# Adding the experts' second-pass outputs in DRAM by accumulating transfers

## The diff under test

The second pass evicts with a plain copy, as the first does. Instead of SyncE's reload and store, GpSimd issues a transfer that adds `ys` to the rows of `y_scr` in DRAM. Its place in GpSimd's order is behind the weight requests of the next pair; the last two steps' adds stand behind three loads of `wv_s`. DVE waits for all adds before the value stage.

```diff
-                def reload_y(i):
-                    t = i % NT
-                    e.wait_ge(s_ye, 2 * (i - 1))
-                    for nh in range(2):
-                        j = 2 * t + nh
-                        e.wait_ge(s_yst[j % 3], 16 * (j // 3 + 1))
-                        e.dma_start(out=yl[i % 2][:, nh * 512:(nh + 1) * 512],
-                                    in_=y_scr[nh][t * 128:(t + 1) * 128, :]).then_inc(s_yl[i % 2], 16)
@@ SyncE
-                    store_y(i)
-                    if NT <= i + 2 < NSTEP:
-                        reload_y(i + 2)
+                    if i < NT:
+                        store_y(i)
@@ GpSimd
+                def add_y(i):
+
+                    t = i - NT
+                    for nh in range(2):
+                        j, j0 = 2 * i + nh, 2 * t + nh
+                        e.wait_ge(s_yst[j0 % 3], 16 * (j0 // 3 + 1))
+                        e.wait_ge(s_ye, j + 1)
+                        e.dma_start(out=y_scr[nh][t * 128:(t + 1) * 128, :], in_=ys[j % 3],
+                                    accum_op=ALU.add).then_inc(s_yad[j % 3], 16)
@@
                 for w in range(NPAIR):
                     ask_ahead(w)
+                    for i in (2 * w - 2, 2 * w - 1):
+                        if i >= NT:
+                            add_y(i)
                 e.wait_ge(s_hm, 8 * NPAIR)
                 for p in range(3):
                     e.dma_start(out=wv_s[p], in_=wv_p[p]).then_inc(s_wv[p], 16)
+                add_y(NSTEP - 2)
+                add_y(NSTEP - 1)
                 e.wait_ge(s_ym, NSTEP)
                 e.dma_start(out=bo_r[0:1, :], in_=bo_h[:, :]).then_inc(m_bo, 16)
                 for i in range(3):
-                    e.wait_ge(s_yst[i], 16 * (2 * NSTEP // 3))
+                    e.wait_ge(s_yad[i], 16 * (2 * NT // 3))
@@ VectorE
                 def evict_y(i):
                     e.wait_ge(s_ym, i + 1)
-                    if i >= NT:
-                        e.wait_ge(s_yl[i % 2], 32 * ((i - NT) // 2 + 1))
                     for nh in range(2):
                         j = 2 * i + nh
-                        if j >= 3:
+                        if 3 <= j < 2 * NT + 3:
                             e.wait_ge(s_yst[j % 3], 16 * (j // 3))
+                        elif j >= 3:
+                            e.wait_ge(s_yad[j % 3], 16 * ((j - 2 * NT) // 3))
                         p = yk[2 * (i % 2) + nh][:]
-                        if i < NT:
-                            e.tensor_copy(ys[j % 3], p).then_inc(s_ye, 1)
-                        else:
-                            e.tensor_add(ys[j % 3], yl[i % 2][:, nh * 512:(nh + 1) * 512],
-                                         p).then_inc(s_ye, 1)
+                        e.tensor_copy(ys[j % 3], p).then_inc(s_ye, 1)
@@
                 diagonals(0)
+                for i in range(3):
+                    e.wait_ge(s_yad[i], 16 * (2 * NT // 3))
```

More of the change, by code:

```diff
@@ L320, in build_program @@
         s_yst = [sem(f"y_stored{i}") for i in range(3)]
-        s_yl = [sem("y_reloaded0"), sem("y_reloaded1")]
+        s_yad = [sem(f"y_added{i}") for i in range(3)]
         s_sco = sem("scores_scaled")
```

## The program it belongs to

```python
xn = _layernorm(x)                                   # x: (2, 8192, 1024)
s = attention(xn)          # per token: 4 heads attend to each other, then @ Wo
# mixture of experts, E=8, DFF=4096, the best 2 of 8 for each token
h = silu(einsum('btd,efd->btef', xn, W1))
y = einsum('btef,edf->bted', h, W2)
g = silu(einsum('bte,bted->btd', gate, y))
x = x + s * g
```

## Where the time went without the edit

| what | us |
|---|---|
| three runs, median (lowest to highest) | 2701.65 (2543.1 to 2805.58) |
| the profiled execution, its own time | 2545.41 |
| its span on the slowest core (core 3) | 2543.8 |
| PE busy with matmuls in the span | 2354.3 (93%) |
| DVE busy | 703.8 (28%) |
| POOL busy | 465.2 (18%) |
| first pass of the experts, 560 to 1235: PE busy | 630.06 of 675.00 |
| second pass, 1235 to 1935: PE busy | 649.38 of 700.00 |
| software queue, share of 16 DMA engines | 48.6% |
| hardware queue, share of 16 DMA engines | 16.2% |

### One profiled run, no edit

The page is one execution under the profiler, slowest core; times in us unless marked ns, Lnnn a source line. Parts: engine busy times, 40 slices in busy tenths (PEclk is TensorE's granted clock), DMA queues, the critical chain, the costliest instruction groups (busy, mean ns, idle before and its releaser), DMA issues.

```text
span 2543.8 us, 41580 instructions; the slowest of 8 cores (2481.0 to 2543.8 us)
## 1 busy us (share of the span) xinstructions
PE 2354.3 (93%) x12433; PEld 1084.7 (43%) x12433; DVE 703.8 (28%) x1092; ACT 583.3 (23%) x912; POOL 465.2 (18%) x501
## 2 busy tenths in 40 slices
PE   4998999988899999999979889999997899989999
PEld 2444444334344444444434444444443344434443
DVE  6444444521111111111111111111113333333231
ACT  4443443332112122112212112211221202011020
POOL 0000002412122222222212222222221211111210
PEclk9999999999999999999999989999998999999999
DMA  8273222567986876595589886888326785663927
GB/s 220 42 211 84 67 42 71 140 105 142 187 165 128 161 168 151 112 182 118 107 170 191 188 173 164 175 211 185 106 76 153 162 148 138 108 164 74 192 63 141
DMA packets 134762, 355.22 MB, mean 140 GB/s; under 512 B 47920, under 2 KB 48304, under 8 KB 124464
## 3 DMA queue, kind: packets, MB, share of 16 engines
q0 software_dynamic: 65312, 218.28, 48.6%
q1 hardware_dynamic: 69264, 134.29, 16.2%
HBM read 1534.41 MB, written 67.90 MB: 630 GB/s over the span
## 4 chain that ended last, share of the span: by engine, by line
PE 75%; DMA 18%; issue 4%; DVE 2%; ACT 0%; SPq 0%; DVEq 0%; POOL 0%; ACTq 0%; POOLq 0%
PE bank L660 18%; PE bank L686 18%; PE bank L806 16%; DMA y_scr<-ys 7%; PE bank L745 7%; PE bank L782 6%; PE bank L757 4%; PE bank L671 3%; DMA out<-zx 2%; PE bank L580 2%; DMA fx<-xr 1%; DMA xl<-x_slots 1%; DMA wp<-wg,tidx 1%; DMA yl<-y_scr 1%; DMA zx<-xr 1%
## 5 line engine op out<-in xcount | busy, mean ns | idle before, releaser
L660 PE MATMUL bank<-wp,xTs 128*128 x2496 | 658.4, 390 | 31.3 <-DMA wp<-wg,tidx 25.8
L686 PE MATMUL bank<-wp,hT 128*128 x2496 | 564.9, 380 | 0.8 <-DVE atn L1242 0.8
L487 POOL DMA_INDIRECT wp<-wg,tidx x312 | 308.4, 989 | 1092.5 <-PE bank L660 565.3
L806 PE MATMUL bank<-xT,wqk 128*128 128x512 bf16 x2048 | 457.7, 382 | 18.8 <-ACT qk L887 11.0
L660 PEld LDWEIGHTS bank<-wp,xTs 128*128 128x128 bf16 x2496 | 241.5, 99 | 359.0 <-issue 190.9
L909 ACT ACTIVATE hs<-bank 128x512 bf16<-128x512 f32 x312 | 186.2, 597 | 812.9 <-PE bank L660 696.1
L686 PEld LDWEIGHTS bank<-wp,hT 128*128 128x128 bf16 x2496 | 238.0, 98 | 260.0 <-issue 2.4
L806 PEld LDWEIGHTS bank<-xT,wqk 128*128 128x128 bf16 x2048 | 196.6, 98 | 264.9 <-issue 40.9
L1124 DVE COPY hT<-bank 128x512 bf16<-128x512 bf16 x312 | 130.6, 423 | 452.8 <-PE bank L671 450.0
L745 PE MATMUL bank<-wv_s,xT 128*128 128x512 bf16 x1024 | 246.9, 385 | 0.0
L887 ACT ACTIVATE qk<-bank,bqk 128x512 bf16<-128x512 f32 x256 | 175.3, 687 | 289.0 <-PE bank L806 281.3
(11 more groups left out here) (149 smaller groups left out, 805.2 us busy)
## 6 DMA issues: line engine op xcount, KB each, us to landing
y_scr<-ys SPq DMA_DIRECT2D x156, 256.0 KB
wo_s<-wo_p POOLq DMA_DIRECT2D x64, 512.0 KB, 8.5
xl<-x_slots SPq DMA_DIRECT2D x78, 256.0 KB
yl<-y_scr SPq DMA_DIRECT2D x78, 256.0 KB
wqk<-wqk_p POOLq DMA_DIRECT2D x7, 2048.0 KB, 14.3
x_slots<-xl SPq DMA_DIRECT2D x3, 3328.0 KB, 23.3
x_st<-xf SPq DMA_DIRECT2D x16, 512.0 KB, 19.4
fx<-xr SPq DMA_DIRECT2D x16, 512.0 KB, 4.1
```

The costliest lines, as they stand in the source:

```text
L487: e.indirect_dma_start(out=wp[k][:, b:b + 8192], out_offset=None, in_=wg[:, :], in_offset=bass.IndirectOffsetOnAxis(ap=tidx[:, c:c + 1], a ...
L660: m = e.matmul(hb[q % 2][:], xTs[i % 4][:, dc * 128:(dc + 1) * 128], weights(c // 2, ats[x][n]), start=(dc == 0), stop=(dc == 7))
L686: m = e.matmul(yk[2 * x + nh][:], hT[x][:, c * 512 + f * 128:c * 512 + (f + 1) * 128], weights(2 + c // 2, ats[x][n]), start=(c == 0 and f ...
L806: i = e.matmul(pj[k % 2][:], wqk[pan % 2][:, b * 1024 + din * 128:b * 1024 + (din + 1) * 128], xT[:, din * 2048 + g * 512:din * 2048 + (g ...
```

## Timing with the edit

Slower: a run takes 4.0% more time than it did.

The changed kernel took 2650.30 us in the median of four runs (2639.84 to 2725.69). The ratio to the kernel before is 1.0403 with a 95% interval of 1.034 to 1.0466: slower by about 4%.

What follows compares the result with a forecast made beforehand. TensorE was taken to bound the second pass, held up by VectorE's in-order queue at pair ends. Losses of 57, 49 and some 10 us, less perhaps 20, gave about 95 us on 2545: 2640 us, range 2560 to 2730.

Steps and rivals of the forecast that it cites:

- Term one: Second pass, pair ends: GpSimd's add frees the buffer 5.7 us later, about 3 us of stall in some 19 pairs, 57 us.
- Term two: Second pass, some seven runs: adds behind a fourth weight piece land about 14 us later, half already paid; 49 us more.
- The sum: Whole kernel: expected losses less perhaps 20 us of today's reload waits, about 95 us on 2545.
- the 20 us to be gained from the reloads: Second pass: removing the reloads takes off perhaps 20 us of today's reload waits.
- third pieces and the final adds: Adds behind third weight pieces, and final adds behind wv_s: some 10 us more.

## Review

### Why the prediction was right in its mechanism, and wrong in its base and its terms

**The main cause.** GpSimd issues each pair's adds right behind the request for the fourth weight piece, in the same software queue. Where a piece is really fetched, the add lands only behind it: at one pair end the adds were issued at 1455.56 us, the piece's packets ran from 1457.0 to 1469.7, and the buffer came free for the eviction at 1471.71. The fourth of a pair's four outputs waits for its buffer 16.8 to 19.2 us, VectorE's copies of the next hidden values stand behind that eviction, and TensorE stands still. Seven pairs of the slowest core took 12.5 to 15.0 us longer by this, 94.7 us together; the other pairs were 7.6 us shorter in all, so its second pass lost 87.1 us (76.5 us in the mean of the eight cores, 656.5 to 733.0). With each pair's first two adds issued ahead of that request the seven waits fell to 4.9 to 6.2 us, and the pass to 682.0 us in the mean; with six output buffers in place of three, and the adds left where they are, it took 641.4 us. The Trainium skill, "DMA: Bandwidth & Descriptors", section "SWDGE vs HWDGE vs iDMA", says that only one software queue is allocated, that adding during a transfer is possible in it alone, and that each DMA engine takes turns between what the software and the hardware path feed it. This case's trace agrees with the first point, as its page shows one software queue (q0) and the add's packets came behind the piece's in it; no run here tests the other two.

**The direction and the route: right.** That the add would free the buffer late, and that this would go through VectorE's queue to TensorE, is what the waits show: TensorE's rose from 20.6 to 104.4 us.

**The number's base: wrong.** The forecast of 2640 us was 95 us added to 2545 us, the one profiled execution, though the runs given had a median of 2701.65 us. Set against that median, 2640 us reads as a kernel that becomes faster, while the argument and the chances said slower. The step that failed is the base: it was taken without a reason. Stated as a ratio the forecast was 1.037, and 1.040 was measured (about 103 us on 2545).

**Term one, 57 us: a landing time from the wrong place.** The prediction charged every one of some 19 pairs with 3 us of stall, because GpSimd issues the add 5.7 us later than SyncE issued the store. That delay is real: near the end of the pass the add is issued 6.3 us after the pair's first eviction began (1924.06 to 1930.39), the store before was issued 0.8 us after it. The latest moment for the copy was read rightly too: the transposes that need it run 11.8 us after that eviction before the change and 11.9 us after it. The step that failed is the time from issue to free buffer. The prediction kept the 6.8 us of the store that it read, in a pair in which a weight piece's packets were moving until 1527.2 us, and put it into all pairs. With no weights moving, the add freed its buffer 4.35 us after its issue (1930.39 to 1934.74), just in time: pairs with waits of 6.5 to 6.7 us grew by 0.3 us at most, and the two with 8.2 and 8.3 us by 3.4 and 1.8 us. The twelve pairs without a fourth piece, charged with 36 us, became 7.6 us shorter.

**Term two, 49 us: right in kind and in count, half the size.** Seven pairs with a fourth piece asked for right before the adds were expected, and seven were found on the slowest core. But 7 us each were charged, on the reading that today's stores already lose half as much by sharing the DMA engines. At those seven pair ends the old stores waited 0.8 to 5.8 us and the pairs took 31.4 to 31.9 us, as little as the pairs without any wait; the long waits of before lay at other pair ends. So the whole delay was new, 13.5 us each in the mean (94.7 / 7), where the two terms had 10 us together.

**The sum: right by luck.** One term too large and one too small came out at about 95 us, near the 103 us measured.

**Part of the size is the clock.** After such a stall TensorE runs its next groups slowly. Busy us by engine, the granted clock (PEclk) and the DMA engines' share and rate, just before a stall of 11.67 us and in the two stretches behind it:

```profile
1452.00:1458.00 6.00, 5.95 (x30) 2.58 (x29) 0.69 (x1) 1.19 (x2) 4.42 (x5) 1.00 0.51 110
1473.00:1477.00 4.00, 4.00 (x16) 1.80 (x15) 0.48 (x2) 0.00 (x0) 2.89 (x3) 0.50 0.75 47
1477.00:1480.00 3.00, 3.00 (x16) 1.42 (x15) 0.42 (x1) 0.62 (x2) 0.00 (x0) 0.70 1.26 213
```

The granted clock was 1.00 (2.4 GHz) while TensorE worked, 0.50 (1.2 GHz) after it had stood, and in between in the next 3 us. Eight matmuls of one group took 3.62 us behind the stall (at 1473.25) and 1.89 us at the full clock (at 1936.27). So at the lower level 4.0 us of work are worth 2.0, and in the next 3.0 us 0.9 more are lost (30%): about 3 us of this stall's cost are the clock's. This was not in the sum.

**Smaller terms.** Of the 20 us to be gained from the reloads some 8 us came in the pass and none in the kernel's time: with plain stores by the hardware queue and neither reload nor add, the second pass took 648.9 us in the mean of the cores against 656.5, and the kernel 2563.93 and 2576.21 us against 2543.40 to 2567.29. With six buffers TensorE waited for weights instead, up to 9.3 us at once, so the weights are the next limit there. The adding itself, which the sum left out, costs: with plain stores in the adds' place the pass was 14 us shorter. For third pieces and the final adds behind three loads of the value weights the sum had 10 us. What follows the pass grew by 16.5 us in the mean of the cores; 5 of them have passed by the first eviction of the value stage (24.6 us after the last pair's first one, against 19.6), behind the final adds. Why the rest is lost stays open: that stretch took 643.7 us, longer still, in the kernel with plain stores by the hardware queue and no adds.

### What to carry to other kernels

A transfer that frees a buffer should not stand behind a bulk prefetch in one queue, however short it is and however little work its engine has; see what is asked for just ahead of it, and count the buffers that it holds. Charge a later transfer only where the wait exceeds the slack, and find that slack at a place of the trace where the wait occurs without harm. Take a transfer's landing time from a place with the traffic that the moved transfer will meet. Compare a pair with the same pair of the other kernel: long waits of before may lie elsewhere than those that the change makes.

### What the runs showed of the hardware

Adding 256 KB in DRAM by a transfer held its buffer about 1.9 us longer than a plain store in the same queue (a wait of 6.5 us against 4.65, without weights in the queue). An add issued 2.4 us earlier, ahead of a weight piece of 2 MB instead of behind it, freed its buffer 11 to 14 us sooner. TensorE's granted clock was 0.50 after it had stood for 11.67 us, and eight matmuls took 3.62 us there against 1.89 us at 1.00.
